# Loads of layer 0's shared weights issued from ScalarE's queue, the output product ahead of all turns of P in the last unit, and z of batch 6 rounded in halves

### Which function is being tuned?

```python
# layer 0, for each of 8 batches of 128 x 512
y = einsum('bsi,boi->bso', x, weight[adapter_ids])       # a 512 x 512 matrix for each batch
gate_logits = einsum('bsd,ed->bse', y, gate_w)            # 8 experts, top 2, softmax
result = einsum('bsd,od->bso', y, base_w) + base_b
low = einsum('bsd,erd->ebsr', y, lora_A)                  # rank 16 for each expert
x = x + result + 2 * einsum('ebsr,eor,bse->bso', low, lora_B, w_full)
# layer 1, attention: 32 query heads on 8 key heads, 512 cached keys and 128 of its own
q, k, v = x @ Wq.T, x @ Wk.T, x @ Wv.T                    # rmsnorm and rope on q and k
o = softmax(q k^T * SCALE, masked) @ v ; y = o @ Wo.T
# layer 1, ffn: z = y @ A_w.T, gated by the top 16 of 64 experts
x = x + 2 * (z_gated @ B_w.T)
```

### What was edited?

There are three parts. First, the loads of `base`, `lg` and `lb` (1,024, 272 and 256 KB) go from the middle of SyncE's list to the head of ScalarE's program, the load of adapter matrix 2 stands in SyncE's list where they stood, and the roundings of these three matrices and their remainders stand ahead of step 0 on ScalarE and VectorE (the order is then base, lg, lb; the sine's quarter turn goes into step 0). TensorE's first `lg` product waits for all of `base` and `lg`. Second, in the last unit `output(u - 1)` and the turn of the router's query stand ahead of the wait for the fourth exponential and of all turns of P; ScalarE copies the query ahead of the first part of P. Third, z of batch 6 is rounded in two halves, as z of batch 7 was already, and TensorE waits for the second half between its second and third matmul.

```diff
@@ -240,13 +240,10 @@
         sp.dma_start(w_raw[0][:, HK2:KT], t["loraT"][bass.ds(first, 1), D // 2:D].rearrange("o (k p) n -> p (o k) n", p=128)).then_inc(s_w0[1], 16)
         sp.dma_start(ident[:, :], t["ident"]).then_inc(s_ident, 16)
         load_w(1)
-        sp.dma_start(lg_raw, t["lgT"].rearrange("(k p) n -> p k n", p=128)).then_inc(s_low_w, 16)
-        sp.dma_start(base_raw[:, :, :], t["baseT"].rearrange("(k p) n -> p k n", p=128)).then_inc(s_base, 16)
-        sp.dma_start(lb_raw, t["loraBT"]).then_inc(s_lb, 16)
         sp.dma_start(iota8[:, :], rows(t["expert"], E0)).then_inc(s_iota, 16)
+        load_w(2)
         sp.dma_start(bias, rows(t["base_b"], D)).then_inc(s_bias, 16)
         load_x(0, 0)
-        load_w(2)
         load_wg(0, 0)
         sp.dma_start(keyno, t["keyno"].rearrange("(o n) -> o n", o=1).to_broadcast([B, L])).then_inc(s_const, 16)
         sp.dma_start(seq_ci[:, :], t["seq"].rearrange("(b o) -> b o", o=1)).then_inc(s_const, 16)
@@ -430,13 +427,7 @@
                 x1T_parts(n - 2)
             y_parts(n)
             if n == 0:
-
-                for half in range(2):
-                    part = slice(HK2 * half, HK2 * (half + 1))
-                    dve.wait_ge(s_whi, 2 + half)
-                    V.tensor_tensor(base_lo[:, part], base_raw[:, part], base_hi[:, part].bitcast(F32), ALU.subtract).then_inc(s_wlo, 1)
-                dve.wait_ge(s_whi, 4)
-                V.tensor_tensor(lb_lo, lb_raw, lb_hi.bitcast(F32), ALU.subtract).then_inc(s_wlo, 1)
+                quarter_on()
             if n > 0:
                 low_parts(n - 1)
             gates(n, None if n == 0 else 1 - slot, rotate_q if n == B - 1 else None,
@@ -452,9 +443,14 @@
         link(V.tensor_tensor(ang, pos[:, :].unsqueeze(2).to_broadcast([128, B, 64]),
                              invf[:, :].unsqueeze(1).to_broadcast([128, B, 64]), ALU.mult))
         angles()
-        dve.wait_ge(s_whi, 1)
+        for half in range(2):
+            part = slice(HK2 * half, HK2 * (half + 1))
+            dve.wait_ge(s_whi, 1 + half)
+            V.tensor_tensor(base_lo[:, part], base_raw[:, part], base_hi[:, part].bitcast(F32), ALU.subtract).then_inc(s_wlo, 1)
+        dve.wait_ge(s_whi, 3)
         V.tensor_tensor(lg_lo, lg_raw, lg_hi.bitcast(F32), ALU.subtract).then_inc(s_wlo, 1)
-        quarter_on()
+        dve.wait_ge(s_whi, 4)
+        V.tensor_tensor(lb_lo, lb_raw, lb_hi.bitcast(F32), ALU.subtract).then_inc(s_wlo, 1)
         schedule(step)
         x1T_parts(B - 2)
         return (lambda: low_parts(B - 1)), (lambda: finish(B - 1, 1)), (lambda: x1T_parts(B - 1)), (lambda: dve.wait_ge(s_mst, 16))
@@ -503,11 +499,6 @@
             if n == 0:
                 act.wait_ge(s_red, 1)
                 A.activation(trig[0], red[0], ACT.Sin).then_inc(s_trig, 1)
-                act.wait_ge(s_base, 16)
-                A.activation(base_hi[:, 0:HK2], base_raw[:, 0:HK2], ACT.Copy).then_inc(s_whi, 1)
-                A.activation(base_hi[:, HK2:KT], base_raw[:, HK2:KT], ACT.Copy).then_inc(s_whi, 1)
-                act.wait_ge(s_lb, 16)
-                A.activation(lb_hi, lb_raw, ACT.Copy).then_inc(s_whi, 1)
                 act.wait_ge(s_red, 2)
                 A.activation(trig[1], red[1], ACT.Sin).then_inc(s_trig, 1)
             if n > 0:
@@ -528,9 +519,17 @@
             if n == B - 2:
                 cached_hi()
 
-        y_copy(0)
+        act.dma_start(base_raw[:, :, :], t["baseT"].rearrange("(k p) n -> p k n", p=128)).then_inc(s_base, 16)
+        act.dma_start(lg_raw, t["lgT"].rearrange("(k p) n -> p k n", p=128)).then_inc(s_low_w, 16)
+        act.dma_start(lb_raw, t["loraBT"]).then_inc(s_lb, 16)
+        act.wait_ge(s_base, 16)
+        A.activation(base_hi[:, 0:HK2], base_raw[:, 0:HK2], ACT.Copy).then_inc(s_whi, 1)
+        A.activation(base_hi[:, HK2:KT], base_raw[:, HK2:KT], ACT.Copy).then_inc(s_whi, 1)
         act.wait_ge(s_low_w, 16)
         A.activation(lg_hi, lg_raw, ACT.Copy).then_inc(s_whi, 1)
+        act.wait_ge(s_lb, 16)
+        A.activation(lb_hi, lb_raw, ACT.Copy).then_inc(s_whi, 1)
+        y_copy(0)
         schedule(step)
         x1T_hi(B - 2)
 
@@ -540,12 +539,10 @@
     def tensor(pe, project_kv, project_q):
         PE = nc.tensor
 
-        def product(out, pairs, start=True, stop=True, second=None):
+        def product(out, pairs, start=True, stop=True):
 
             terms = [(a[i], w[j]) for i, j in ((0, 0), (0, 1), (1, 0)) for a, w in pairs]
             for m, (a, w) in enumerate(terms):
-                if second is not None and m == len(pairs):
-                    pe.wait_ge(*second)
                 mm = PE.matmul(out, a, w, start=start and m == 0, stop=stop and m == len(terms) - 1)
             return mm
 
@@ -589,18 +586,16 @@
             if n > 0:
                 low_turn(n - 1)
             if n == 0:
-                pe.wait_ge(s_wlo, 1)
+                pe.wait_ge(s_wlo, 3)
             pe.wait_ge(s_ylo, n + 1)
             product(p_lg[:, 0:NLG], [((yT_hi[:, k, :], yT_lo[:, k, :]), (lg_hi[:, k, :], lg_lo[:, k, :]))
                                      for k in range(KT)]).then_inc(s_lg, 1)
-            if n == 0:
-                pe.wait_ge(s_whi, 3)
-            else:
+            if n > 0:
                 if n == 1:
                     pe.wait_ge(s_wlo, 4)
                 low_out(n - 1, 1 - slot)
             product(p_r[slot][:, :], [((yT_hi[:, k, :], yT_lo[:, k, :]), (base_hi[:, k, :], base_lo[:, k, :]))
-                                      for k in range(KT)], stop=False, second=(s_wlo, 3) if n == 0 else None).then_inc(s_base_mm, 1)
+                                      for k in range(KT)], stop=False).then_inc(s_base_mm, 1)
             if n > 0:
                 x1_turn(n - 1)
             if n == B - 2:
@@ -748,7 +743,7 @@
                         pe.wait_ge(s_zlo, B)
                     for k in range(KT):
                         if half == 0 and m == 0 and k % 2 == 0:
-                            pe.wait_ge(s_zhi, B + k // 2)
+                            pe.wait_ge(s_zhi, B + 1 + k // 2)
                         if half == 0 and m == 0 and k == 0:
                             pe.wait_ge(s_res, B - 2)
                         mm = PE.matmul(p_last[half], zT[i][:, k], b_w[j][:, k, D // 2 * half:D // 2 * (half + 1)],
@@ -765,6 +760,8 @@
                     pe.wait_ge(s_zlo, n + 1)
                 i, j = PASSES[m]
                 for k in range(KT):
+                    if m == 0 and k == KT // 2 and n == B - 2:
+                        pe.wait_ge(s_zhi, n + 2)
                     mm = PE.matmul(p_o[n], zT[i][:, k], b_w[j][:, k], start=(m == 0 and k == 0), stop=(m == 2 and k == KT - 1))
                 if m == 2:
                     mm.then_inc(s_o, 1)
@@ -818,7 +815,7 @@
 
         def z_hi(n):
             act.wait_ge(s_zT, n + 1)
-            if n == B - 1:
+            if n >= B - 2:
                 for half in range(2):
                     part = slice(KT // 2 * half, KT // 2 * (half + 1))
                     A.activation(zT[0][:, part], p_zT[:, part], ACT.Copy).then_inc(s_zhi, 1)
@@ -859,7 +856,7 @@
             V.tensor_tensor(yT[1][:, n % 2], p_y[n], yT[0][:, n % 2].bitcast(F32), ALU.subtract).then_inc(s_ylo, 1)
 
         def z_lo(n):
-            dve.wait_ge(s_zhi, n + 1 + (n == B - 1))
+            dve.wait_ge(s_zhi, n + 1 + max(0, n + 3 - B))
             V.tensor_tensor(zT[1], p_zT, zT[0].bitcast(F32), ALU.subtract).then_inc(s_zlo, 1)
 
         def gated(n, inside_chain=None):
@@ -1229,13 +1226,11 @@
             turn_y(0)
             scores(u, (2, 3))
             inside(0)
-            pe.wait_ge(s_ex, 4 * u + 4)
-            p_turn(u, 0)
-            p_turn(u, 1)
             output(u - 1)
             turn_q(0)
-            p_turn(u, 2)
-            p_turn(u, 3)
+            pe.wait_ge(s_ex, 4 * u + 4)
+            for k in range(4):
+                p_turn(u, k)
             pe.wait_ge(s_vs, u + 1)
             pv(u, 1, 0)
             p_turn(u, 4)
@@ -1350,8 +1345,8 @@
                              accum_out=den[:, h:h + 1]).then_inc(s_ex, 1)
                 if h == 1:
                     out_hi(u - 1)
+            q_copy(0)
             p_hi(u, 0)
-            q_copy(0)
             p_hi(u, 1)
             qT_copy(0)
             for k in range(2, KTILES):
```

### What did one profiled run look like?

The page is one execution under the profiler, slowest core; times in us unless marked ns, Lnnn a source line. Parts: engine busy times, 40 slices in busy tenths (PEclk is TensorE's granted clock), DMA queues, the critical chain, the costliest instruction groups (busy, mean ns, idle before and its releaser), DMA issues.

```text
span 1237.4 us, 32486 instructions
## 1 busy us (share of the span) xinstructions
PE 1225.3 (99%) x7162; PEld 1056.0 (85%) x7162; DVE 859.6 (69%) x2203; ACT 720.3 (58%) x1953; POOL 675.3 (55%) x741
## 2 busy tenths in 40 slices
PE   8999999999999999999999999999999999999998
PEld 4778888888888888888888888888888888888887
DVE  4656677676677676677676677676676776776665
ACT  3336656666655666655666655666665666555622
POOL 0546566655566655566655566655566655566300
PEclk9999999999999999999999999999999999999999
DMA  8965434344334344333334333334333434334301
GB/s 276 340 189 151 114 89 113 106 112 109 109 92 114 106 111 111 109 92 111 108 110 113 99 101 108 111 106 117 99 101 107 113 106 117 90 109 106 90 23 46
DMA packets 216778, 143.31 MB, mean 116 GB/s; under 512 B 163875, under 2 KB 177324, under 8 KB 216756
## 3 DMA queue, kind: packets, MB, share of 16 engines
q1 hardware_dynamic: 191476, 77.31, 24.7%
q10 hardware_dynamic: 20160, 48.96, 11.2%
q0 software_dynamic: 5120, 16.78, 4.9%
HBM read 134.43 MB, written 8.53 MB: 116 GB/s over the span
## 4 chain that ended last, share of the span: by engine, by line
PE 96%; DVE 1%; ACT 1%; DMA 1%; SPq 0%; POOL 0%; issue 0%; ACTq 0%; POOLq 0%
PE b_o L1178 18%; PE bank L1150 18%; PE b_y L1165 14%; PE b_q L1123 14%; PE bank L1171 12%; PE b_kv L1112 7%; PE b_q L1133 2%; PE b_kv L560 2%; PE b_o L768 1%; PE bank L549 1%; PE bank L740 1%; PE b_y L549 1%; DMA junk<-in_lgT 1%; PE b_o L549 1%; PE b_kv L1130 1%
## 5 line engine op out<-in xcount | busy, mean ns | idle before, releaser
L1304 ACT ACTIVATE P<-P,nb,rstd 128x640 f32<-128x640 f32 x252 | 231.7, 920 | 324.6 <-DVE nb L1432 318.1
L1426 DVE CUSTOM_DVE_ANT_0 P<-bank,mask 128x640 f32<-128x640 f32 x256 | 211.0, 824 | 121.8 <-PE bank L1150 114.4
L1280 ACT ACTIVATE pT_hi<-bank 128x512 fp32r<-128x512 f32 x320 | 179.5, 613 | 58.9 <-PE bank L1171 58.9
L1408 DVE TENSOR_TENSOR pT_lo<-bank,pT_hi 128x512 fp32r<-128x512 f32 x320 | 201.6, 675 | 1.4 <-ACT pT_hi L1280 1.4
L1534 POOL TENSOR_TENSOR oT_lo<-oT,oT_hi 128x512 fp32r<-128x512 f32 x64 | 82.5, 1289 | 196.2 <-ACT oT_hi L1284 196.1
L1171 PEld LDWEIGHTS bank<-ident,P 128*128 128x128 f32 x1280 | 146.4, 140 | 36.3 <-ACT P L1304 18.3
L1171 PE MATMUL bank<-ident,P 128*128 128x128 f32 x1280 | 174.4, 275 | 0.7 <-ACT P L1349 0.7
L1178 PE MATMUL b_o<-pT_hi,v_hi 128*128 128x512 f32 x320 | 138.3, 432 | 1.3 <-DVE pT_lo L1408 1.3
L1123 PE MATMUL b_q<-wg_hi,xT 128*128 (+1 forms) x512 | 138.2, 391 | 0.0
L1178 PE MATMUL b_o<-pT_lo,v_hi 128*128 128x512 f32 x320 | 126.3, 395 | 0.0
L1178 PE MATMUL b_o<-pT_hi,v_lo 128*128 128x512 f32 x320 | 125.6, 393 | 0.0
(11 more groups left out here) (243 smaller groups left out, 2661.2 us busy)
## 6 DMA issues: line engine op xcount, KB each, us to landing
xT<-x1T_dram ACTq DMA_DIRECT2D x62, 512.0 KB, 4.2
wg_raw<-in_wg SPq DMA_DIRECT2D x71, 320.0 KB, 4.1
raw<-in_kT SPq DMA_DIRECT2D x1024, 16.0 KB
bc<-rden_dram SPq DMA_DIRECT2D x64, 256.0 KB, 3.1
mask<-mask_dram ACTq DMA_DIRECT2D x62, 160.0 KB, 4.4
adapter<-in_loraT SPq DMA_DIRECT2D x5, 1024.0 KB, 7.1
x1T_dram<-base_raw ACTq DMA_DIRECT2D x8, 512.0 KB, 4.6
adapter<-in_xT SPq DMA_DIRECT2D x8, 256.0 KB, 9.2
```

The source lines that it names most:

```text
L1280: A.activation(pT_hi[:, k % NPT], bank[(k % 4) // 2][:, 512 * (k % 2):512 * (k % 2) + 512], ACT.Copy).then_inc(s_pth, 1)
L1304: A.activation(P[:, h], P[:, h], ACT.Exp, bias=nb[:, h:h + 1], scale=rstd[:, par, h:h + 1], accum_out=den[:, h:h + 1]).then_inc(s_ex, 1)
L1408: V.tensor_tensor(pT_lo[:, k % NPT], bank[(k % 4) // 2][:, 512 * (k % 2):512 * (k % 2) + 512], pT_hi[:, k % NPT].bitcast(F32), ALU.subtrac ...
L1426: V.tensor_tensor_reduce(out=halves(P[:, h]), in0=bank[h % 2][:, :].rearrange("p (t n) -> p t n", t=2)[:, :, 0:NKEY // 2], in1=halves(mask ...
```

### How fast was the old version?

| | |
|---|---|
| median of 3 runs | 1239.4 us (1238.66 to 1240.73) |
| the profiled execution | 1239.64 us |
| its span in the profile | 1237.4 us |
| TensorE (PE) busy | 1225.3 us, 99% |
| VectorE (DVE), ScalarE (ACT), GpSimd (POOL) busy | 69%, 58%, 55% |
| chain that ended last | PE 96%, DVE 1%, ACT 1%, DMA 1% |
| granted clock of TensorE | 1.00 |
| DMA | 143.31 MB, mean 116 GB/s |

### What did the forecast say?

The prediction took TensorE, busy 99% of the span, as the bound, so only its waits at the two ends could be won: 0.4 + 0.6 + 0.3 = 1.3 us off 1239.4 gives 1238.1 us, range 1235.6 to 1240.2.

### What happened to the run time?

Run time stayed within half a per cent, up by 0.31%.

The changed kernel takes 1242.67 us (median of 9 runs, 1241.93 to 1243.11) against 1238.66 us (1237.47 to 1241.01) for the kernel before on the same chip: a ratio of 1.0031 with a 95% interval of 1.0022 to 1.0040. It is slower by about 0.3%. The profiled execution took 1241.93 us, with a span of 1239.7 us against 1237.4 us.

A forecast was written before the change was run, and what follows sets the result against it.

The forecast's parts named there:

- The bottleneck and the idle DMA stretch: Whole span: TensorE bounds, busy 99%; at the start, DMA half idle from 3 to 6 us takes 0.8 of 1.6 MB.
- the landing: At the start: adapter matrix of batch 1 lands between -0.5 and +2 us later, most likely +0.7, leaving 0.4 us gain.
- the 1.10 us won by rounding early: Start: waits before the first lg product (0.84 us) and second pass of base (0.26 us) vanish when weights are rounded early.
- the wait of 1.48 us for adapter matrix 1: At the start: TensorE waits 1.48 us for the adapter matrix and x of batch 1, which land at 15.29 us.
- between the two ends nothing waits for a DMA: Between start and last unit: nothing is waited for by DMA, so the gains should reach the end.
- The late parts: Last unit: output product fills a wait of the turns of P, 0.6 us; z of batch 6 in halves, 0.3 us.
- The 0.71 us wait: Last unit: the turns of P waited 0.71 us for the fourth exponential; the output product fills it, counted as 0.6 us.
- the 0.69 us wait: Last unit: the wait for z of batch 6 shrinks by 0.3 us, as its first half comes earlier than the whole.
- The way to a slower kernel: Start: shared matrices delay batch 1's adapter matrix by over 3 us, TensorE idles, about 1241 us; chance of slower 0.06.

### Why was the prediction wrong?

The forecast was 1238.1 us, a gain of 1.3 us that would count as no change; the kernel took 1242.67 us, above the highest time allowed for (1240.2 us), and was 0.31% slower.

**The main cause.** The three shared matrices (1.6 MB) now go ahead of the adapter matrix of batch 0, the one load that TensorE needs first. The half of that matrix that the first product waits for lands at 11.3 us in place of 7.6 us, TensorE stands idle for 5.22 us, and its granted clock falls to half, the 1.2 GHz level, so the adapter product takes 5.32 us in place of 3.67 us. With nothing but these three loads moved in the kernel before, the kernel took 1242.08 us against 1238.6 us (ratio 1.0027), within the intervals the whole loss. Two other causes fall. That the new order in the last unit and z in halves cost time: with only these two the ratio was 0.9997. That rounding the shared matrices ahead of step 0 holds up the copy of y: these roundings were not moved in the kernel that showed the loss.

**The bottleneck and the idle DMA stretch: right in part.** The forecast took TensorE as the bottleneck and counted 0.8 MB of room for the early loads from 3 to 6 us. TensorE is busy 99% of the span, and that stretch did take the early bytes (98 GB/s before, 366 after). But in the kernel before the most urgent load came right behind the quiet time: adapter matrix 0 is issued only at 4.05 us, once its address has been read. 0.5 MB moved ahead cost it nothing (the product at 7.45 us, 7.66 before), 1.0 MB cost 1.4 us and 1.6 MB 3.6 us.

**The step that failed: which load is delayed.** The forecast let "the landing" move by 0.7 us and took that off the 1.10 us won by rounding early. It took the wait of 1.48 us for adapter matrix 1 as the only one at the start that the bytes could lengthen, and did not work out the landing of adapter matrix 0. There was slack: the first product ended at 11.33 us, its transposes came at 12.11 us, and the second product waited until 15.29 us. The delay of 3.7 us and the longer product took all of it and more: the second product starts at 19.03 us with no wait for data. From the rows of the kernel before it could have been estimated: 1.6 MB less the 0.8 MB that fit the idle stretch is 0.8 MB, and at 367 GB/s that is 2.2 us. The measured 3.7 us is more; the DMA moved only 233 GB/s from 6 to 9 us, which by the same count is another (367 - 233) x 3 us = 0.4 MB or 1.1 us. The Trainium skill, "DMA: Bandwidth & Descriptors", section "Issuing engines are not separate DMA queues", says that DMAs started by different engines run on the same 16 DMA engines and interleave. The trace agrees that they share the engines: three small loads at the head of SyncE's list (0.5, 4 and 32 KB) took 6.8 to 6.9 us to land, 2.2 to 2.9 us before.

**The clock was not in the sum.** The forecast had no term for a fallen clock. With 34 products of zeros ahead of the first adapter product in place of 14, the changed kernel took 1239.81 us (ratio 1.0009) and the clock stayed at 1.00; the product took 3.67 us. So the fallen clock is, by the medians, the larger part of the loss, about 2.3 of 4 us; in the two traces it is the 1.65 us by which the product is longer. The Trainium skill, "TensorE: Matmul & The Clock Gate", section "Part 1: The HAM clock gate", has the two levels of 1.2 and 2.4 GHz; the granted clock of 0.50 in this stretch and 1.00 after it agree. In the profiled execution and one more the mean granted clock was 0.999, in the other seven of the nine runs 0.997, and these seven took 1242.39 to 1243.11 us, the two 1241.93 and 1241.97 us. So the median lies 0.7 us above the profiled time. With the loads alone moved there were the same two kinds, 1.3 us or more apart.

**A term that I did not have: the store in step 3.** The first store of x1 transposed (512 KB) took 7.8 us to land, 6.4 us before, and ScalarE may not write the next x1 transposed until it has. TensorE lost 1.05 us there. The forecast said that between the two ends nothing waits for a DMA; that held for TensorE's own waits in the kernel before, but ScalarE was already waiting 3.17 us for this store, just short of TensorE's path. In every kernel traced with some or all of the three loads moved, 0.6 to 1.15 us were lost there, and none with only the late parts of the change. Why the store is slower there, which bytes it meets, was not isolated.

**The 1.10 us of the roundings: the waits are gone, the gain is not.** The forecast counted 0.84 + 0.26 = 1.10 us for TensorE's waits ahead of the first lg product and of the second pass of base, which rounding these matrices early would remove. TensorE now comes to the one at 22.07 us and to the other at 24.73 us, later than the 19.84 and 22.63 us at which their parts were ready in the kernel before. The two waits were gone too with the loads alone moved and the roundings left where they stood, so the early roundings were not needed for it.

**The late parts: the mechanism was right, the size too large.** I counted 0.6 us for the output product put ahead of the turns of P and 0.3 us for z of batch 6 in halves, 0.9 us; the traces show 0.6 us together. The 0.71 us wait is gone, but 0.19 us of a new wait for a remainder of P turned stands in its place, and the half of z is ready 0.2 us earlier (0.39 us in place of 0.61 us), so the 0.69 us wait shrank to 0.47 us.

**The sum by the traces:** 2.0 us at the end of step 0, 1.05 us in step 3, 0.6 us won at the end, and about 0.1 us elsewhere less, give the 2.3 us between the two spans. The medians are 4.0 us apart: the kernel before was profiled in an execution 1.0 us above its median, and the changed one 0.7 us below its own. Where the 1.0 us of the kernel before lie is not shown, as none of its shorter executions was traced.

**The way to a slower kernel.** The forecast did name a delay of over 3 us, by DMA engines that both queues share, as the way to about 1241 us, and gave a slower kernel 6%. The mechanism was this one, but for the matrix of batch 1 in place of that of batch 0, and without the clock.

### What carries over to other kernels?

Before a load is moved into an idle stretch of the DMA engines, ask whose load comes next behind it, and count the bytes: what does not fit the stretch delays that load, whichever engine issues it. At the start of a kernel the first thing to protect is the operand of the first product, since an idle TensorE can pay twice, for the wait and for the clock: it did here after 3.93 and 5.22 us of idle time. And a time won early is only kept if the waits hidden just behind TensorE's path, here a store whose buffer is written again, come earlier too: 3.0 us won at the end of step 0 by an early load of 0.5 MB left no difference that could be measured.

### What did the hardware show beyond that?

- With the early loads the DMA engines were not at their limit all the time until the matrix landed: in the changed kernel they moved 366 GB/s from 3 to 6 us, only 233 GB/s from 6 to 9 us, and 400 GB/s from 9 to 12 us, with the two halves of the adapter matrix issued at 4.47 and 5.06 us. Its delay is thus larger than the bytes alone give, and no run here tells why.
- The two queues did not share evenly. In the changed kernel base (1 MB), issued from ScalarE's queue at 0.70 us, landed 5.6 us later; x transposed of batch 0 (256 KB), issued from SyncE's queue at 1.11 us, took 6.3 us, 2.7 us before, and so landed behind it.
- An idle time of 1.68 us ahead of the first product (the base load alone moved) left the granted clock at 1.00 in the traced execution; with 3.93 us (all three loads moved) and with 5.22 us (the changed kernel) it fell to 0.50. How long the product then took does not follow the wait: 6.51 us with the 3.93 us, 5.32 us with the 5.22 us. In the first trace the clock had fallen by 11 us, before the product started, and was back at 1.00 from 17 us; in the second it was still at 1.00 from 10 to 11 us, while TensorE was idle, and back at 1.00 from 15 us. The mean clock was 0.997 in the first and 0.999 in the second, and each of the two kernels has executions of both kinds.
